# Expert products in high and low parts, and another order of the projections in self attention

## The edit

In the experts the gathered rows and the up and gate weights are each split in two F32R tiles: high (a copy by ScalarE) and low (the original less the high part, by VectorE). Each product becomes six F32R matmuls, high with high, low with high and high with low, where it was two in fp32. The weights are packed, edge last, as they are split. TensorE's order becomes edge product, gate product, turn of the next rows, down product of the expert before, up product. Weights are loaded again once their low part is made. GpSimd still gathers rows four experts deep, with the same wait counted otherwise. In self attention a tile projects keys, values and then queries in one place, ahead of the turn and the attend of the earlier tiles.

```diff
--- before.py
+++ after.py
@@ -632,12 +632,13 @@
     N = SLOT_TILES * P
     FF = 2 * F0
     EDGE = FF - P
+    PRODUCTS = ((0, 0), (1, 0), (0, 1))
     with Space(nc, "chosen") as sp:
         wgu = [sp.sb(f"wgu{s}", [P, KT, 2 * FF]) for s in range(4)]
-        w_edge = [sp.sb(f"w_edge{s}", [P, KT, 2, EDGE]) for s in range(2)]
+        wgu_parts = [[sp.sb(f"wgu{s}_{a}", [P, KT, 2 * FF], F32R) for a in range(2)] for s in range(2)]
         wd = [sp.sb(f"wd{s}", [P, 2, D]) for s in range(4)]
         rows = [sp.sb(f"rows{s}", [P, SLOT_TILES, ROW]) for s in range(4)]
-        x_t = [sp.sb(f"x_t{s}", [P, KT, N]) for s in range(2)]
+        x_t = [[sp.sb(f"x_t{s}_{a}", [P, KT, N], F32R) for a in range(2)] for s in range(2)]
         gated = sp.sb("gated", [P, 2, N])
         hidden = [sp.sb(f"hidden{s}", [P, 2, N]) for s in range(2)]
         y = [sp.sb(f"y{s}", [P, SLOT_TILES, D]) for s in range(4)]
@@ -650,10 +651,22 @@
         d_loaded = [sp.sem(f"d_loaded{s}") for s in range(4)]
         gathered = [sp.sem(f"gathered{s}") for s in range(4)]
         y_stored = [sp.sem(f"y_stored{s}") for s in range(4)]
...
+        def main_of(t):
+            return t[:, :, :].rearrange("p c (u f) -> p c u f", u=2)[:, :, :, 0:P]
+
+        def edge_of(t):
+            return t[:, :, :].rearrange("p c (u f) -> p c u f", u=2)[:, :, :, P:FF]
+
+        def packed_main(t):
+            return t[:, :, 0:2 * P].rearrange("p c (u f) -> p c u f", u=2)
+
+        def packed_edge(t):
+            return t[:, :, 2 * P:2 * FF].rearrange("p c (u f) -> p c u f", u=2)
 
         def turns(engine, step):
 
@@ -694,7 +707,7 @@
                     load_down(s, s)
                 with sync.Fori(0, E0 // 4 - 1) as i:
                     for s in range(4):
-                        sync.wait_ge(edge_made, i * 4 + (s + 1))
+                        sync.wait_ge(wgu_low, i * 8 + (2 * s + 2))
                         load_up(i * 4 + (s + 4), s)
                         sync.wait_ge(y_made, i * 4 + (s + 1))
                         load_down(i * 4 + (s + 4), s)
@@ -716,28 +729,31 @@
                     nc.gpsimd.memset(hidden[s][0:P - EDGE, 1, :], 0.0).then_inc(zeroed, 1)
                 for e in range(4):
                     gather(e)
                 for e in range(E0):
-                    if e + 4 < E0:
-                        pool.wait_ge(y_scaled, e + 1)
+                    if e >= 1 and e + 3 < E0:
+                        pool.wait_ge(y_scaled, e)
                         pool.sem_inc(issued, 1)
-                        gather(e + 4)
+                        gather(e + 3)
 
...
-                def product(to, weights, e, s, done):
-                    for c in range(KT):
-                        last = nc.tensor.matmul(to[:, 0:N], weights(c), x_t[s % 2][:, c, :], start=(c == 0), stop=(c == KT - 1))
+                def product(to, weights, s, done):
+                    for a, b in PRODUCTS:
+                        for c in range(KT):
+                            last = nc.tensor.matmul(to[:, 0:N], weights(a, c), x_t[s % 2][b][:, c, :],
+                                                    start=(c == 0 and a + b == 0), stop=(c == KT - 1 and b == 1))
                     last.then_inc(done, 1)
 
                 def down(e, i, s):
@@ -756,21 +772,23 @@
                 turn_x(0, 0, 0)
 
                 def step(e, i, s):
-                    pe.wait_ge(gu_loaded[s], i * 16 + 16)
-                    pe.wait_ge(x_copied, e * KT + KT)
+                    parts = wgu_parts[s % 2]
+                    pe.wait_ge(wgu_low, e * 2 + 1)
+                    pe.wait_ge(x_low, e * KT + KT)
+                    if at_least(e, 1):
+                        pe.wait_ge(edge_hidden, e)
+                    product(ps_e, lambda a, c: parts[a][:, c, 2 * P:2 * FF], s, edge_made)
                     if at_least(e, 1):
                         pe.wait_ge(main_gated, e)
-                    product(ps_g, lambda c: wgu[s][:, c, 0:P], e, s, gate_made)
+                    pe.wait_ge(wgu_low, e * 2 + 2)
+                    product(ps_g, lambda a, c: parts[a][:, c, 0:P], s, gate_made)
+                    if not is_last(e):
+                        turn_x(e + 1, i + (s + 1) // 4, (s + 1) % 4)
                     if at_least(e, 1):
                         down(e - 1, i - (1 if s == 0 else 0), (s - 1) % 4)
+                    if at_least(e, 1):
                         pe.wait_ge(main_hidden, e)
-                    product(ps_u, lambda c: wgu[s][:, c, FF:FF + P], e, s, up_made)
-                    if not is_last(e):
-                        turn_x(e + 1, i + (s + 1) // 4, (s + 1) % 4)
-                    pe.wait_ge(packed, e + 1)
-                    if at_least(e, 1):
-                        pe.wait_ge(edge_hidden, e)
-                    product(ps_e, lambda c: w_edge[s % 2][:, c, :, :].rearrange("p a f -> p (a f)"), e, s, edge_made)
+                    product(ps_u, lambda a, c: parts[a][:, c, P:2 * P], s, up_made)
 
                 turns(pe, step)
                 down(E0 - 1, E0 // 4 - 1, 3)
@@ -781,33 +799,33 @@
                     for c in range(KT):
                         act.wait_ge(x_turned, e * KT + (c + 1))
                         if at_least(e, 2) and c == 0:
-                            act.wait_ge(edge_made, e - 1)
-                        nc.scalar.copy(x_t[s % 2][:, c, :], ps_x[:, c, 0:N]).then_inc(x_copied, 1)
-
-                def pack(e, i, s):
+                            act.wait_ge(up_made, e - 1)
+                        nc.scalar.copy(x_t[s % 2][0][:, c, :], ps_x[:, c, 0:N]).then_inc(x_copied, 1)
+
+                def up_high(e, i, s):
                     act.wait_ge(gu_loaded[s], i * 16 + 16)
                     if at_least(e, 2):
-                        act.wait_ge(edge_made, e - 1)
-                    nc.scalar.copy(w_edge[s % 2][:, :, :, :],
-                                   wgu[s][:, :, :].rearrange("p c (a f) -> p c a f", a=2)[:, :, :, P:FF]).then_inc(packed, 1)
+                        act.wait_ge(up_made, e - 1)
+                    nc.scalar.copy(packed_edge(wgu_parts[s % 2][0]), edge_of(wgu[s])).then_inc(wgu_high, 1)
+                    nc.scalar.copy(packed_main(wgu_parts[s % 2][0]), main_of(wgu[s])).then_inc(wgu_high, 1)
 
                 act.wait_ge(zeroed, 6)
-                pack(0, 0, 0)
+                up_high(0, 0, 0)
                 take_x(0, 0)
 
                 def step(e, i, s):
+                    act.wait_ge(edge_made, e + 1)
+                    if at_least(e, 1):
+                        act.wait_ge(edge_hidden, e)
+                    nc.scalar.activation(gated[P - EDGE:P, 1, :], ps_e[0:EDGE, 0:N], ACT.Silu).then_inc(edge_gated, 1)
+                    if not is_last(e):
+                        up_high(e + 1, i + (s + 1) // 4, (s + 1) % 4)
                     act.wait_ge(gate_made, e + 1)
                     if at_least(e, 1):
                         act.wait_ge(main_hidden, e)
                     nc.scalar.activation(gated[:, 0, :], ps_g[:, 0:N], ACT.Silu).then_inc(main_gated, 1)
                     if not is_last(e):
-                        pack(e + 1, i + (s + 1) // 4, (s + 1) % 4)
-                    if not is_last(e):
                         take_x(e + 1, s + 1)
-                    act.wait_ge(edge_made, e + 1)
-                    if at_least(e, 1):
-                        act.wait_ge(edge_hidden, e)
-                    nc.scalar.activation(gated[P - EDGE:P, 1, :], ps_e[0:EDGE, 0:N], ACT.Silu).then_inc(edge_gated, 1)
...
+                def take_low(e, s):
+                    for c in range(KT):
+                        dve.wait_ge(x_copied, e * KT + (c + 1))
+                        nc.vector.tensor_tensor(x_t[s % 2][1][:, c, :], ps_x[:, c, 0:N], x_t[s % 2][0][:, c, :], ALU.subtract
+                                                ).then_inc(x_low, 1)
+
+                def weights_low(e, s):
+                    parts = wgu_parts[s % 2]
+                    dve.wait_ge(wgu_high, e * 2 + 1)
+                    nc.vector.tensor_tensor(packed_edge(parts[1]), edge_of(wgu[s]), packed_edge(parts[0]), ALU.subtract).then_inc(wgu_low, 1)
+                    dve.wait_ge(wgu_high, e * 2 + 2)
+                    nc.vector.tensor_tensor(packed_main(parts[1]), main_of(wgu[s]), packed_main(parts[0]), ALU.subtract).then_inc(wgu_low, 1)
+
+                dve.wait_ge(zeroed, 6)
+                weights_low(0, 0)
+                take_low(0, 0)
+
                 def step(e, i, s):
+                    dve.wait_ge(edge_gated, e + 1)
+                    if at_least(e, 2):
+                        dve.wait_ge(y_made, e - 1)
+                    nc.vector.tensor_tensor(hidden[s % 2][P - EDGE:P, 1, :], gated[P - EDGE:P, 1, :], ps_e[P - EDGE:P, 0:N],
+                                            ALU.mult).then_inc(edge_hidden, 1)
+                    if not is_last(e):
+                        weights_low(e + 1, (s + 1) % 4)
+                    if not is_last(e):
```

(27 more changed lines are left out.)

## The computation

```python
def _L0_attn_ref(x, W_kqv):
    ...
    kqv = jnp.einsum('bse,fe->bsf', x, W_kqv)
    k, q, v = jnp.split(kqv, 3, axis=-1)
    ...
    score = jnp.einsum('bhqd,bhkd->bhqk', q, k) / scale + bias[None]
    causal = jnp.tril(jnp.ones((S, S), dtype=bool))
    score = jnp.where(causal[None, None], score, -jnp.inf)
    attn = jax.nn.softmax(score, axis=-1)
    out = jnp.einsum('bhqk,bhkd->bhqd', attn, v)
    return out.transpose(0, 2, 1, 3).reshape(B, S, E)

def _L0_ffn_ref(hidden_states, gate_w, w_gate, w_up, w_down):
    TOP_K = 8
    ...
    g = jax.lax.ragged_dot(sorted_tokens, jnp.swapaxes(w_gate, 1, 2), group_sizes)
    u = jax.lax.ragged_dot(sorted_tokens, jnp.swapaxes(w_up, 1, 2), group_sizes)
    h = jax.nn.silu(g) * u
    out = jax.lax.ragged_dot(h, jnp.swapaxes(w_down, 1, 2), group_sizes)
    ...
x = x + _L0_attn_ref(_layernorm(x, axis=-1), L0_attn_W_kqv)
x = x + _L0_ffn_ref(_layernorm(x, axis=-1), L0_ffn_gate_w, L0_ffn_w_gate, L0_ffn_w_up, L0_ffn_w_down)
```

## The kernel as it stood

| | before |
|---|---|
| median of 3 runs | 3344.36 us (3337.41 to 3345.31) |
| the profiled execution's own time | 3346.91 us |
| its span | 3345.1 us |
| mean granted TensorE clock over the span | 0.927 |
| TensorE busy, 980 to 1200 us (experts) | 218.01 of 220 us, granted clock 1.00 |
| VectorE, ScalarE, GpSimd busy there | 69.11, 62.52, 83.08 us |
| DMA there | 198 GB/s |
| gather of rows, issue to landing | 2.9 / 3.8 / 4.4 us (min, median, max) |
| from one expert to the next | 7.43 us |
| turn of an expert's rows, start to start of the next work | 0.66 us |
| down product, start to start of the next work | 2.66 us |
| self attention, from one tile to the next | 6.78 us |
| VectorE idle before a tile's scores there | 1.18 us |

### One profiled run, no edit

One profiled execution on the slowest core, in us unless ns is written; L12 is line 12 of the kernel. 1 busy time (PEld: TensorE's weight loads), 2 busy tenths in 40 slices (PEclk: granted clock), 3 DMA queues, 4 the chain that ended last, 5 costly groups with the idle time before them and its releaser, 6 DMA issues. The chain is left out here.

```text
span 3345.1 us, 63106 instructions
## 1 busy us (share of the span) xinstructions
PE 2829.7 (85%) x20167; PEld 2264.0 (68%) x20167; DVE 2013.9 (60%) x4200; ACT 1683.3 (50%) x3874; POOL 1263.0 (38%) x1245
## 2 busy tenths in 40 slices
PE   5999996740899998499999999997688958887998
PEld 4888885630566666378787777785267627756887
DVE  3666665649233332576676676764488558855776
ACT  3777774420222222266666666664467447743332
POOL 2444443002433332444544454531177418731110
PEclk8999998855899999699999999998789979998999
DMA  1111110000666664321212111110000000000000
GB/s 60 35 37 38 35 38 13 3 27 15 189 202 196 198 199 147 130 60 51 62 51 58 56 52 57 56 44 28 0 1 1 1 0 1 1 1 26 24 24 32
DMA packets 114934, 187.87 MB, mean 56 GB/s; under 512 B 21299, under 2 KB 75893, under 8 KB 114181
## 3 DMA queue, kind: packets, MB, share of 16 engines
q1 hardware_dynamic: 95474, 129.27, 12.3%
q0 software_dynamic: 15360, 48.25, 5.3%
q10 hardware_dynamic: 3986, 8.83, 0.7%
HBM read 147.53 MB, written 38.70 MB: 56 GB/s over the span
## 5 line engine op out<-in xcount | busy, mean ns | idle before, releaser
L2640 POOL TENSOR_TENSOR mamba_scan_inp<-mamba_dtu,mamba_scan_b_all 128x512 f32<-128x512 f32 x256 | 320.1, 1275 | 103.7 <-ACT mamba_scan_b_all L2657 50.3
L2765 DVE TENSOR_TENSOR_SCAN mamba_scan_h<-mamba_scan_dec,mamba_scan_inp 128x512 f32<-128x512 f32 x256 | 298.3, 1208 | 30.0 <-ACT mamba_scan_dec L2664 27.1
L711 POOL DMA_INDIRECT chosen_rows<-table,top_slots x192 | 182.2, 949 | 283.6 <-DVE chosen_y L821 233.6
L1873 PE MATMUL cross_ps_s<-cross_kv_t,cross_q_keys 128*128 128x290 f32 x1536 | 254.3, 307 | 22.4 <-ACT cross_kv_t L2055 16.8
L1873 PEld LDWEIGHTS cross_ps_s<-cross_kv_t,cross_q_keys 128*128 128x128 f32 x1536 | 222.7, 191 | 54.6 <-issue 23.4
L1318 POOL TENSOR_TENSOR cross_in_probs<-cross_in_probs,cross_in_row 128x514 f32<-128x514 f32 x128 | 133.9, 1046 | 264.2 <-DVE cross_in_row L1535 264.2
L2079 ACT ACTIVATE cross_probs<-cross_ps_s,cross_row 128x289 f32<-128x289 f32 x256 | 128.6, 503 | 189.9 <-DVE cross_row L2274 189.7
L1907 PE MATMUL cross_ps_z<-cross_probs_t,cross_kv 128*128 128x512 f32 x768 | 219.7, 408 | 1.1
L2664 ACT ACTIVATE mamba_scan_dec<-mamba_dt,mamba_decay 128x496 f32<-128x496 f32 x256 | 173.2, 679 | 80.0 <-DVE mamba_scan_h L2765 80.0
L361 PE MATMUL moe_experts_pair<-moe_experts_x,moe_experts_wgu 128*128 128x512 f32 x816 | 200.0, 394 | 15.6 <-POOL moe_experts_wd L337 15.6
L821 DVE TENSOR_SCALAR chosen_y<-chosen_ps_y,chosen_rows 128x256 f32<-128x256 f32 x192 | 81.1, 478 | 208.8 <-PE chosen_ps_y L751 208.8
(11 more groups left out here) (333 smaller groups left out, 6909.6 us busy)
## 6 DMA issues: line engine op xcount, KB each, us to landing
chosen_wgu<-in_L_ffn_up SPq DMA_DIRECT2D x64, 384.0 KB, 3.7
y_rows<-chosen_y SPq DMA_DIRECT2D x64, 384.0 KB, 2.4
cross_in_ctx_t<-in_ctx_t SPq DMA_DIRECT2D x64, 257.0 KB, 2.7
cross_raw<-in_ctx SPq DMA_DIRECT2D x64, 256.0 KB, 2.8
cross_kv_tail<-tail_parts SPq DMA_DIRECT2D x64, 99.0 KB
chosen_wd<-in_L_ffn_down SPq DMA_DIRECT2D x64, 96.0 KB
tail_parts<-cross_latent_parts SPq DMA_DIRECT2D x48, 128.0 KB
moe_experts_wgu<-in_L_ffn_up SPq DMA_DIRECT2D x17, 256.0 KB, 2.6
```

The lines of the kernel that those rows point to most:

```text
L711: nc.gpsimd.indirect_dma_start(rows[e % 4][:, r, :], None, table[:, :], bass.IndirectOffsetOnAxis(ap=slots[:, e, r:r + 1], axis=0)).then_i ...
L1873: last = nc.tensor.matmul(ps_s[:, g % 2, 0:COLS], q_keys[a][:, c, s4, g * P:(g + 1) * P], kv_t[s2][b][:, c, :], start=(c == 0 and a + b == 0),
L2640: nc.gpsimd.tensor_tensor(inp[c][:, :], dtu[:, c, q * NQ:(q + 1) * NQ], b_all[s][:, :], ALU.mult).then_inc(fed, 1)
L2765: v.tensor_tensor_scan(h[s][c][:, :], dec[c % 2][:, :], inp[c][:, :], 0.0, ALU.mult, ALU.add).then_inc(scanned, 1)
```

## Forecast, written ahead of the run

TensorE was taken to bound the experts: 63 us over 64 experts, cut to 53 us for late gathers, plus 12 us in self attention, less about 1 us, gave 64 us saved and 3280 us, range 3258 to 3308 us.

## On the chip

The edit saved 2.5% of the run time.

The changed kernel takes 3258.36 us (median of 4 runs, 3256.92 to 3259.76), the kernel before 3343.26 us (4 runs). The ratio is 0.9749, with a 95% interval from 0.9732 to 0.9766. The profiled execution took 3256.92 us, with a span of 3255.1 us.

A forecast was written before the change was run, and what follows sets the result against it.

The forecast's parts named there:

- Products in F32R: In each expert, three products as six F32R matmuls take 1.04 us instead of 1.29, saving 3 x 0.25 us.
- The wait ahead of the down product: In each expert, the new order removes the 0.24 us the down product waits for the edge half of hidden.
- Added work hidden: Per expert, ScalarE gets about 0.6 us and VectorE about 2.2 us more, both staying under TensorE's 6.45 us.
- The late gathers: In the experts, the gather's loop takes 12.9 us over two experts; some gathers come late, so 6.6 us a step.
- The feared way to a slower kernel: In the experts, store, weights and gather start together, gathers land 3 us later, 7.8 us an expert, 3357 us; slower 0.04.
- Self attention: Value projection moved ahead fills TensorE's wait for the softmax: about 0.8 us a tile, 12 us in 16 tiles.
- First and last experts: At the start and end of the experts' stage, about 1 us is lost.

## Review

### Why the prediction was right, and where it was off

**The main cause.** TensorE is the bound of the experts before and after, and the change gives it less to do. With the products put back to fp32 in the new order the kernel took 3305.4 us against 3258.4, so the F32R parts alone are worth 47 us of the 84. In that run ScalarE and VectorE still made the high and low parts. The self attention is worth 19.5 us: with that part alone the kernel before went from 3342.0 to 3322.5 us. The 17 us between 3322.5 and 3305.4 are the new order of the experts' work. These 84 us are counted from 3342.0 us; beside the changed kernel itself the kernel before took 3343.3 us. The forecast was 3280 us with a range of 3258 to 3308; the measured 3258.4 lies at its very edge, and the terms that were off are judged below.

**Products in F32R: right.** The forecast took 0.25 us off each of three products, from F32R matmuls in another stage scaled by their columns. The edge product measured 1.04 us after 1.29, and the whole step lost 0.75 us when only the arithmetic changed. An fp32 matmul of 384 columns takes 0.645 us in the trace and one in F32R 0.173 us, and six in F32R stand against two in fp32. What the high and low parts cost falls on other engines. True fp32 takes four passes through the array, says the Trainium skill ("FP8 and Floating Point Precision", section "TensorE Precision Notes"); the trace agrees roughly, with 3.7 times the time of the F32R matmul. The Trainium skill ("TensorE: Matmul & The Clock Gate", section "Wait — 56ns, not 53.3ns?") puts back-to-back matmuls at N / 2.4 GHz plus 2.5 ns, an estimate of 162.5 ns for 384 columns; the trace shows 173 ns, and the measured value is the one to reckon with.

**The wait ahead of the down product: right, a little small.** The forecast took out the 0.24 us in which the down product waited for the edge half of hidden. The order alone shortened the step from 7.43 to 7.12 us, 0.31 us; the other 0.07 us are in the down product, which took 2.59 us from its start to that of the up product, where it was 2.66.

**Added work hidden: right.** The forecast gave VectorE 2.2 us more for each expert and ScalarE 0.6, both under TensorE's work. VectorE went from 2.3 to 4.4 us an expert and ScalarE from 2.1 to 2.6, and TensorE had no gap. That rests on the order: with the next rows turned behind the up product instead, TensorE stood 1.29 us an expert waiting for the rows' low part, the step became 7.96 us, and the kernel took 3357.7 us in its single run, slower than before the change.

**The late gathers: this step failed.** The forecast added up a loop over two experts of 12.9 us, saw it level with TensorE's 6.45 us a step, and put 0.15 us on each expert for gathers that come late. None did: TensorE was busy for all of 220.00 us, and the step was 6.37. The gather's term was mis-sized. Scale's end to landing was put at 8.1 us, from a third gather that had been issued late (1.32 us idle before it). That was the latest of the 54 between 900 and 1300 us of the trace of before: the others start 3.3 us after the scale's end, two of them 3.6. One expert earlier, for example, it is 3.32 us (from 1102.21) and not 4.33:

```profile
1100.94 1.27 DVE L821 TENSOR_SCALAR chosen_y<-chosen_ps_y,chosen_rows 128x256 f32<-128x256 f32 x3 [3.32 <-PE chosen_ps_y L751]
...
1105.53 0.95 POOL L711 DMA_INDIRECT chosen_rows<-table,top_slots  x1 [0.30 <-issue]
```

In the changed kernel the third starts 3.35 us after the scale's end (1005.09 to 1008.44) and lands 3.4 us on, 6.75 us in all, and 1.2 us ahead of the turn that reads it at 1013.00 (0.4 us ahead with the slowest landing of the stage, 4.2 us). From the turn's start to the scale's end pass 4.8 us more, so the loop is 11.6 us, 5.8 an expert, well under TensorE's 6.37. The feared way to a slower kernel, gathers that land 3 us later because the store, the weights and the gather start together, didn't come either: the median landing went from 3.8 to 3.4 us. The loop itself was no fancy: with the gather held back by 1.8 us the kernel took 3280.6 us (3281 had been worked out from these numbers, though with a step of 6.72 us where it was 6.80), and by 2.85 us, 3324.9 us. This allowance, and the down product that got 0.07 us shorter, explain some 10 and 5 us of the 21.6 by which the forecast missed (64 x 0.15 and 64 x 0.07); the self attention below makes up 8.6 more, and the later start of the experts (2.8 us where 1 was foreseen) takes some back.

**Self attention: right in its mechanism, too small.** The value projection stood between VectorE's mask and the scores, and moving it ahead was to bring 0.8 us a tile, 12 us. The steady step fell by 0.94 us (6.78 to 5.84) and the stage by 20.6 us: 10.3 us in eleven such steps, 3.2 in the first four, and 7.1 in slow tiles that are gone. The slow ones are five tiles of 7.7 to 8.9 us, which the forecast left out although the trace of before had them. Two things go with them. The granted clock was 0.86 to 0.88 over 50 us where TensorE waited 2.0 us in a tile; with the query projection done twice, which fills half of that wait, it was 1.00 and the stage 4.1 us shorter, though the 2.2 us by which that run was shorter weren't clear of noise. The same wait doesn't always cost the clock: from 650 to 675 us of the kernel before it was 0.98. The Trainium skill says that activity releases the throttle ("TensorE: Matmul & The Clock Gate", section "What's actually happening"), and the trace agrees: from 600 to 650 us the clock was 1.00 with the queries done twice and in every kernel that had the new order of self attention. And TensorE has gaps of 0.8 to 1.0 us in its issue; in the kernel before three fell into the values and the scores, on the chain, while a fourth of 0.50 us, in the keys, moved no step, and in the changed kernel the two gaps that show (0.41 and 0.22 us, in the value projection) moved no step. That the shorter chain hides such gaps is argued from where they fall; no run moved them.

**First and last experts: about as said.** 1 us was foreseen. From the last score of self attention to the first scale pass 182.8 us instead of 180.0, and the last two steps together got 1.7 us more off than two steady ones (5.72 and 4.70 us after 7.43 and 6.78).

### What to carry to other kernels

Where TensorE is the bound, an fp32 product split in three F32R ones takes a fifth less of TensorE's time (1.04 us instead of 1.29 here) if other engines have room for the split, and the split must be started early enough: turn or load the next operand ahead of the longest product that doesn't need it. When a duration for a forecast is read from a timeline, compare the same row in the steps beside it: here the latest of 54 gathers stood for all of them. When an operand is read earlier in a step, close the loop from the release of its buffer, through the DMA, to the read, with the durations of the steady state, and compare it with the bound; here 1.2 us were left. In a stage in which one engine waits for another in every tile, look at the slow tiles too: here they vanished with the shorter chain, and were a third of what it gained.

### What the runs showed of the hardware

- TensorE's granted clock was 0.86 to 0.88 from 600 to 650 us of the kernel before, a mix of its two levels, 1.2 and 2.4 GHz. With about 1 us of useless matmuls added to each tile it was 1.00, and the stage was 4.1 us shorter, not longer (one trace of each).
- With the gathers held back by 2.85 us, seven down products behind waits of 1.9 to 2.1 us took 3.5 to 4.1 us instead of 2.41. Over two of them the granted clock was 0.58 and 0.59, where it was 1.00 over one of 2.41 us. Other waits of the same length, one of 2.01 us among them, had no such product behind them.
- The down product (12 records) took 2.41 us from start to start when an F32R product followed, 2.59 us when an fp32 one did with the same neighbours otherwise, and the up product behind it 1.24 us where the other F32R products took 1.04. The two together gave back 0.23 us, nearly what the other products gave.
- The gathers did not slow down though DMA went from 198 to 232 GB/s in this stage: issue to landing was 3.8 us before and 3.4 after.
